# First attention's scores for each sequence on their own, and both of its products on plain float32 operands

### What does this kernel compute?

```python
q = lora_linear(x, wq, aq, bq, adapter_indices).reshape(B, Tt, H, D)
k = lora_linear(x, wk, ak, bk, adapter_indices).reshape(B, Tt, HKV, D)
v = lora_linear(x, wv, av, bv, adapter_indices).reshape(B, Tt, HKV, D)
q = apply_rope(q, positions, D, THETA)
k = apply_rope(k, positions, D, THETA)
qg = q.reshape(B, Tt, HKV, G, D)
logits = jnp.einsum('bqhgd,bkhd->bhgqk', qg, k) * scale
logits = jnp.where(mask, logits, jnp.finfo(logits.dtype).min)   # causal, 32 x 32 for each sequence
p = jax.nn.softmax(logits, axis=-1)
o = jnp.einsum('bhgqk,bkhd->bqhgd', p, v).reshape(B, Tt, H * D)
return lora_linear(o, wo, ao, bo, adapter_indices)
...
x = x + _L0_attn_ref(_L0_cond_ref(x, ...), ...)
x = x + _L0_ffn_ref(_L0_cond2_ref(x, ...), ...)
```

### Which lines change?

q and k after the rotation stay float32 in one tile each (k in two buffers) instead of going through ScalarE and GpSimd into hi and lo; the values and the probabilities likewise. The scores of a tile are four products, one for each sequence: 128 rows, that sequence's 32 keys as the weights and its 4 x 32 queries as the columns, each with its result on its own 32 partitions of one bank. VectorE turns them from there. The products with the values are one product of 32 rows for each sequence instead of three.

```diff
             def scores(s):
-                pe.wait_ge(qk_ok, s * 5 + 5)
+                pe.wait_ge(roped, s * 5 + 5)
                 for t in range(TILES):
-                    ins = three(att[:, t, :], (k_hi[:, tile(t)], k_lo[:, tile(t)]),
-                                (q_hi[:, :, tile(t)], q_lo[:, :, tile(t)]), True, True)
+                    for b in range(4):
+                        mine = slice(t * P + b * T, t * P + b * T + T)
+                        ins = nc.tensor.matmul(att[quarter(b), 0, tile(t)], k_f[s % 2][:, mine], q_f[:, :, mine],
+                                               start=True, stop=True)
                 ins.then_inc(s_full, 1)

             def values(s):
-                pe.wait_ge(p_ok, s + 1)
-                pe.wait_ge(s_evac, s * 4 + 4)
+                pe.wait_ge(pT_ok, s + 1)
+                pe.wait_ge(s_evac, s + 1)
                 taken(("vT", s))
                 for t in range(TILES):
                     heads = slice(t * GROUP, (t + 1) * GROUP)
-                    for i, (v, p) in enumerate(((v_hi, p_hi), (v_lo, p_hi), (v_hi, p_lo))):
-                        for b in range(4):
-                            ins = nc.tensor.matmul(att[:, b, tile(t)], v[quarter(b), t, :], p[quarter(b), heads, :],
-                                                   start=i == 0, stop=i == 2)
+                    for b in range(4):
+                        ins = nc.tensor.matmul(att[:, b, tile(t)], v_t[quarter(b), t, :], pT[quarter(b), heads, :],
+                                               start=True, stop=True)
                 ins.then_inc(pv_full, 1)
...
+            def turned_out(s):
+                name = "vT", s
+                copy(v_t[:, :, :], full(name)[:, :].rearrange("p (t d) -> p t d", t=TILES))\
+                    .then_inc(ring_free[USE[name][0]], 1)
...
-            def scores_out(s):
-                act.wait_ge(s_full, s + 1)
-                if s:
-                    act.wait_ge(sT_free, s)
-                for b in range(4):
-                    src = att[quarter(b), :, :].rearrange("p a (g t) -> p a g t", g=GROUP)
-                    copy(sT[quarter(b), :, :].rearrange("p (a g) t -> p a g t", a=TILES), src[:, :, :, quarter(b)])\
-                        .then_inc(s_evac, 1)
...
-                    dve.wait_ge(qk_ok, at - 1)
+                    dve.wait_ge(roped, at - 1)
...
-                tt(r_cos[:, half, :], r_cos[:, half, :], r_sin[:, half, :], ALU.add).then_inc(rope_sum, 1)
+                dst = k_f[s % 2][:, :] if which == "k" else q_f[:, int(which[1]), :]
+                tt(dst, r_cos[:, half, :], r_sin[:, half, :], ALU.add).then_inc(roped, 1)
...
-                dve.wait_ge(s_evac, s * 4 + 4)
-                nc.vector.transpose(sc[:, :, :], sT[:, :, :]).then_inc(sT_free, 1)
-                dve.wait_ge(sT_free, s + 1)
+                dve.wait_ge(s_full, s + 1)
+                turned = att[:, 0, :].rearrange("p (a t) -> p a t", t=T)
+                nc.vector.transpose(sc[:, :, :], turned).then_inc(s_evac, 1)
+                dve.wait_ge(s_evac, s + 1)
```

More of the change, by code:

```diff
@@ L251, in build @@
             roping = sb("roping", [P, 4, CT], of=first)
-            q_hi, q_lo = (sb(n, [P, GROUP, CT], F32R, first) for n in ("q_hi", "q_lo"))
-            v_hi, v_lo = (sb(n, [P, TILES, P], F32R, first) for n in ("v_hi", "v_lo"))
+            q_f = sb("q_f", [P, GROUP, CT], of=first)
+            v_t = sb("v_t", [P, TILES, P], of=first)
             h_hi, h_lo = (sb(n, [P, 4, CT], F32R, first) for n in ("h_hi", "h_lo"))
@@ L256, in build @@
             own = sb("own", [P, CHUNKS, CT], U8, first)
-            k_hi, k_lo = (sb(n, [P, CT], F32R, first) for n in ("k_hi", "k_lo"))
-            p_hi, p_lo = (sb(n, [P, TILES * GROUP, T], F32R, first) for n in ("p_hi", "p_lo"))
-            sT, sc, pT = (sb(n, [P, TILES * GROUP, T], of=first) for n in ("sT", "sc", "pT"))
+            k_f = [sb(f"k_f{i}", [P, CT], of=first) for i in range(2)]
+            sc, pT = (sb(n, [P, TILES * GROUP, T], of=first) for n in ("sc", "pT"))
             mask_u = sb("mask_u", [P, CHUNKS * TILES, T], U8, first)
@@ L294, in build @@
         ha_hi_ok, ha_ok, ho_f_ok, ho_hi_ok, ho_ok = sems("ha_hi_ok ha_ok ho_f_ok ho_hi_ok ho_ok")
-        rope_part, rope_sum, qk_hi_ok, qk_ok, v_hi_ok = sems("rope_part rope_sum qk_hi_ok qk_ok v_hi_ok")
-        s_full, s_evac, sT_free, sub_ok, exp_ok, pT_ok, p_hi_ok, p_ok, softening = sems(
-            "s_full s_evac sT_free sub_ok exp_ok pT_ok p_hi_ok p_ok softening")
+        rope_part, roped = sems("rope_part roped")
+        s_full, s_evac, sub_ok, exp_ok, pT_ok, softening = sems(
+            "s_full s_evac sub_ok exp_ok pT_ok softening")
         pv_full, o_hi_ok, o_ok = sems("pv_full o_hi_ok o_ok")
@@ L774, in hidden_o @@
                 copy(h_hi[:, 3, :], h_f[:, 0, :]).then_inc(ho_hi_ok, 1)
[L776 to L779, removed]
             def values_f(which, i):
@@ L810, in exponent @@
                 nc.scalar.activation(s, s, ACT.Exp, scale=scale).then_inc(exp_ok, 1)
-            def probs_hi(g, p, whole):
-                act.wait_ge(pT_ok, g + 1)
-                copy(p, whole).then_inc(p_hi_ok, 1)
             def step(s):
@@ L818, in step @@
                 ends = k == KVH - 1 and c < CHUNKS - 1
-                qk_out("k", s, k_hi[:, :])
                 refill("k", s)
-                if k == 0 and c:
-                    pass
                 values_f("v", s)
                 refill("v", s)
-                qk_out("q0", s, q_hi[:, 0, :])
                 refill("q0", s)
-                qk_out("q1", s, q_hi[:, 1, :])
                 if s:
@@ L830, in step @@
                 refill("q1", s)
-                qk_out("q2", s, q_hi[:, 2, :])
                 refill("q2", s)
-                qk_out("q3", s, q_hi[:, 3, :])
-                out = full(("vT", s))
-                copy(v_hi[:, :, :], out[:, :].rearrange("p (t d) -> p t d", t=TILES)).then_inc(v_hi_ok, 1)
+                turned_out(s)
                 refill("q3", s)
@@ L845, in step @@
                         hidden_a(i, c + 1)
-                scores_out(s)
                 exponent(s, sc[:, :, :], HD ** -0.5)
@@ L852, in step_end @@
                     refill("y1", s - 1)
-                probs_hi(s, p_hi[:, :, :], pT[:, :, :])
                 if s:
@@ L1105, in add_b @@
                     free(name, tt(y_acc[:, j, :], full(name)[:, :], y_acc[:, j, :], ALU.add))
[L1107 to L1111, removed]
             def wide(x):
@@ L1136, in softmax_second @@
                 nc.vector.transpose(turned, s).then_inc(pT_ok, 1)
-            def probs_lo(g, p, whole, hi):
-                dve.wait_ge(p_hi_ok, g + 1)
-                tt(p, whole, f(hi), ALU.subtract).then_inc(p_ok, 1)
             def step(s):
@@ L1150, in step @@
                 rope("q3", s)
-                values_lo(s)
                 if s == 0:
@@ L1171, in step @@
                     add_y("y2", s - 1)
-                probs_lo(s, p_lo[:, :, :], pT[:, :, :], p_hi[:, :, :])
                 if s < 2:
@@ L1340, in _ @@
                 step(s)
-            dve.wait_ge(qk_ok, STEPS * 5)
+            dve.wait_ge(roped, STEPS * 5)
             keys_out(0)
@@ L1401, in hidden_o @@
                 lo(h_lo[:, 3, :], h_f[:, 0, :], h_hi[:, 3, :]).then_inc(ho_ok, 1)
[L1403 to L1406, removed]
             def step(s):
@@ L1410, in step @@
                 ends = k == KVH - 1 and c < CHUNKS - 1
-                qk_lo("k", s, k_lo[:, :], k_hi[:, :])
                 refill("k", s)
@@ L1414, in step @@
                 for g in range(GROUP):
-                    qk_lo(f"q{g}", s, q_lo[:, g, :], q_hi[:, g, :])
                     refill(f"q{g}", s)
@@ L1483, in _ @@
                 step(s)
+            pool.wait_ge(roped, STEPS * 5)
             for x in v2_t:
```

### Where does the old version spend its time?

The page is one execution under the profiler, slowest core; times in us unless marked ns, Lnnn a source line. Parts: engine busy times, 40 slices in busy tenths (PEclk is TensorE's granted clock), DMA queues, the critical chain, the costliest instruction groups (busy, mean ns, idle before and its releaser), DMA issues.

```text
span 1854.4 us, 27612 instructions
## 1 busy us (share of the span) xinstructions
PE 1745.0 (94%) x10656; PEld 1429.6 (77%) x10656; DVE 1258.9 (68%) x1854; ACT 808.3 (44%) x1400; POOL 1011.0 (55%) x726
## 2 busy tenths in 40 slices
PE   6789999999999999999999999999987988989887
PEld 4568888878888887888888788888775777777765
DVE  3797767677776767677676767777666667565632
ACT  4335444443444444344434434444455565454531
POOL 6546655665666566565656656565534544436340
PEclk9889999999999999999999999999998999999989
DMA  5223332333333233333323333332233222233311
GB/s 174 64 63 91 90 96 77 89 102 95 91 90 96 75 90 100 98 91 89 95 73 94 92 105 91 85 96 74 80 97 102 79 69 74 67 119 88 106 43 46
DMA packets 77746, 163.98 MB, mean 88 GB/s; under 512 B 8880, under 2 KB 9136, under 8 KB 76720
## 3 DMA queue, kind: packets, MB, share of 16 engines
q1 hardware_dynamic: 77616, 162.21, 29.4%
HBM read 153.78 MB, written 8.39 MB: 87 GB/s over the span
## 4 chain that ended last, share of the span: by engine, by line
PE 77%; DVE 11%; ACT 3%; POOL 3%; issue 3%; DMA 2%; POOLq 0%; DVEq 0%; SPq 0%; ACTq 0%
PE ring L433 23%; PE ring L434 22%; PE ring L435 22%; PE att L505 2%; POOL w_lo L1375 2%; PE att L433 2%; PE att L435 2%; PE att L434 2%; ACT sT L724 1%; PE ring L470 1%; DMA raw<-in_stream 1%; DVE sc L1135 1%; PE att L569 1%; DVE sc L1118 1%; PE ring L580 1%
## 5 line engine op out<-in xcount | busy, mean ns | idle before, releaser
L1375 POOL TENSOR_TENSOR w_lo<-raw,w_hi 128x512 fp32r<-128x512 f32 (+1 forms) x472 | 697.7, 1493 | 362.0 <-ACT w_hi L724 361.7
L433 PE MATMUL ring<-act_hi,w_hi 128*128 128x512 f32 x1200 | 478.8, 399 | 25.7 <-POOL w_lo L1375 17.1
L434 PE MATMUL ring<-act_hi,w_lo 128*128 128x512 f32 x1200 | 471.9, 393 | 0.0
L435 PE MATMUL ring<-act_lo,w_hi 128*128 128x512 f32 x1200 | 471.3, 393 | 0.0
L724 ACT ACTIVATE w_hi<-raw 128x512 fp32r<-128x512 f32 (+1 forms) x472 | 309.0, 677 | 93.2 <-DMA raw<-in_stream 49.4
L1375 POOL TENSOR_TENSOR q_lo<-roping,q_hi 128x512 fp32r<-128x512 f32 x128 | 166.2, 1298 | 242.9 <-ACT q_hi L724 242.9
L433 PEld LDWEIGHTS ring<-act_hi,w_hi 128*128 128x128 f32 x1200 | 228.3, 190 | 78.1 <-issue 17.3
L433 PE MATMUL ring<-o_hi,w_hi 128*128 128x512 f32 x704 | 278.0, 395 | 9.8 <-DVE o_lo L1089 8.1
L434 PE MATMUL ring<-o_hi,w_lo 128*128 128x512 f32 x704 | 275.7, 392 | 0.0
L435 PE MATMUL ring<-o_lo,w_hi 128*128 128x512 f32 x704 | 275.7, 392 | 0.0
L724 ACT ACTIVATE q_hi<-roping 128x512 fp32r<-128x512 f32 x128 | 81.0, 633 | 425.3 <-DVE roping L1084 425.3
(11 more groups left out here) (113 smaller groups left out, 2266.2 us busy)
## 6 DMA issues: line engine op xcount, KB each, us to landing
raw<-in_stream SPq DMA_DIRECT2D x232, 320.0 KB, 2.9
raw<-in_stream SPq DMA_DIRECT2D x240, 256.0 KB, 2.6
raw<-in_xT SPq DMA_DIRECT2D x16, 256.0 KB, 2.9
y_T<-y_acc SPq DMA_DIRECT2D x4, 1024.0 KB, 4.8
raw<-y_T SPq DMA_DIRECT2D x16, 256.0 KB, 3.2
x<-in_xT SPq DMA_DIRECT2D x16, 256.0 KB, 3.7
out_T<-x SPq DMA_DIRECT2D x3, 1024.0 KB, 5.0
out_T<-x SPq DMA_DIRECT2D x4, 256.0 KB, 2.2
```

Source lines behind the costliest of these rows:

```text
L433: nc.tensor.matmul(out, w[0], x[0], start=start, stop=False)
L434: nc.tensor.matmul(out, w[1], x[0], start=False, stop=False)
L435: return nc.tensor.matmul(out, w[0], x[1], start=False, stop=stop)
L1375: return nc.gpsimd.tensor_tensor(out, whole, f(hi), ALU.subtract)
```

### What were the times without the change?

| | |
|---|---|
| time, median of 3 | 1856.25 us |
| the profiled execution's own time | 1856.18 us |
| its span | 1854.4 us |
| TensorE products (PE), busy | 1745.0 us, 94% |
| TensorE weight loads (PEld) | 1429.6 us, 77% |
| VectorE (DVE) | 1258.9 us, 68% |
| ScalarE (ACT) | 808.3 us, 44% |
| GpSimd (POOL) | 1011.0 us, 55% |
| chain that ended last | PE 77%, DVE 11%, ACT 3%, POOL 3% |

### What happened to the run time?

Run time went down by 4.0%.

The kernel after the change takes 1781.16 us (median of 4 runs, 1779.5 to 1782.66), against 1855.64 us before (median of 4): the ratio is 0.9597 (95% interval 0.9581 to 0.9614), 74.5 us less. The forecast was 1819 us with a range of 1788 to 1850: faster, as forecast, but by twice as much, and outside the range.

What follows compares the result with a forecast made beforehand. TensorE was taken to bound the first attention; scores falling from 2.78 to 1.43 us, less 0.2, save 1.15 us a step, 37 us in all, values nothing: 1819 us, range 1788 to 1850, faster at 0.78.

Steps and rivals of the forecast that it cites:

- TensorE bounds the first attention: First attention, 70 to 1330 us: TensorE sets the pace, busy 1240.9 of 1260 us, longest wait (o_lo) only 8.1 us.
- Four groups of columns overlap like four groups of rows: First attention's 16 new score products: four fill the array side by side, taking 1.43 us a step instead of 2.78.
- The price of the products: Plain float32 products of 128 columns, read from the second attention: 0.089 us each, four at a time on row groups.
- "Nothing gained" by the products with the values: First attention's 16 plain float32 products with the values: about 1.43 us a step against 1.49 for 48, no gain.
- 0.2 us for changing the division: Around the score products of each step: some 0.2 us lost for changing the array's division before and after.
- Faster loads of narrower weights, a few tens of us at the lower end: Score products with 32 columns of weights: narrower weights could load faster, giving the range's lower end a few tens of us.
- Nothing for the relieved engines: ScalarE, VectorE and GpSimd lose splits and score copies, but TensorE does not wait for them: counted as nothing.
- The way to the other side, no overlap and 1956 us: Column groups don't overlap: scores 5.7 us a step, 2.9 more plus 0.2, kernel near 1956 us; slower given 0.18.

### Why was the prediction half right?

**The main cause: TensorE's own time in each of the 32 steps fell by 1.88 us. 1.55 us of this by its rows is the scores, whose 16 float32 products run four at a time on four groups of 32 columns, and 0.39 us the products with the values, which are 32 records on TensorE instead of 48.** (A record is one entry of TensorE in the trace; a plain float32 product leaves two.) The scores took 2.76 us a step (597.06 to 599.82 on the chain) and take 1.01 plus 0.2 for changing the array's division; the products of probabilities and values went from 1.49 to 1.10. That is 1.94 by these rows against 1.88 measured from step to step (39.13 to 37.25), 60 of the 74.5 us in 32 steps. With the scores alone taken back to hi and lo parts the kernel took 1839.9 us, with the value products alone taken back 1798.1, against 1781.2 with both new and 1855.6 before: 58.8 and 17.0 us.

**TensorE bounds the first attention: right.** It was busy for 1240.9 of 1260 us there. With the passes that split q and k put back on ScalarE and GpSimd, their results unread, a step stayed at 37.25 us.

**Four groups of columns overlap like four groups of rows: right, but assumed.** The prediction had no row that showed it and said so. Issuing the same 16 products so that four in a row use the same columns stretched them from 1.01 to 2.39 us, and the kernel to 1822.3 us. The Trainium skill, TensorEngine Tiling (Array Packing), section Theoretical Speedup, gives up to 4x for a dimension of at most 32. The trace agrees: a product holds its group for 0.22 us in either order, 16 of them one after another would take about 3.5 us (an estimate), and four groups side by side took 1.01. The factor between the two orders is only 2.4 because in the slower one two groups still overlap most of the time.

**The price of the products: the step that failed.** The prediction read 0.089 us for a float32 product of 128 columns from the second attention, and so put 1.43 us for 16 into its sum, for the scores and for the values alike. They measured 1.01 and 1.10. The stretch that it read (1395.71 to 1398.56 us) ran at a mean granted clock of 0.63: 1.00 up to 1396.45 and then 0.50, the lower of TensorE's two levels, 1.2 GHz, after TensorE had stood idle for 2.04 us waiting for pT. Another pass of 64 such records in the same trace, at 1378.77 us after an idle time of 1.01, ran at 1.00 and took 1.86 us, 0.058 us a product; the 16 score products of the second attention took 1.17 us at 1.00 and 1.74 at 0.62. The Trainium skill, TensorE: Matmul & The Clock Gate, section What's actually happening, calls the throttled state the default and says that activity releases it. These two passes agree so far that the low stretch follows the longer wait. In the steps of the first attention the clock is 1.00, so the price at 1.00 was the one to take: 0.93 us for 16 products. With it the same sum would have come to about 1.65 us a step for the scores (2.78 less 0.93 and 0.2) and 0.56 for the values (1.49 less 0.93), 71 us in all and 1785 us (an estimate). That would have lain near the 1781 measured partly by luck: blocks of 16 took somewhat more than 0.93 us, and the gain at the start and the borders was not in the sum.

**"Nothing gained" by the products with the values: wrong, by the same row.** The prediction set a price at clock 0.63 (1.43 us for 32 records) against a price at clock 1.00 (1.49 for 48). Measured at 1.00 they are 1.10 and 1.49: 0.39 us a step, 12.5 us in all, and 17.0 us with that part alone undone.

**0.2 us for changing the division: right.** The product after the scores holds 0.43 us on the chain instead of 0.23. The Trainium skill, TensorEngine Tiling (Array Packing), section Key Properties, says that a change of the tiling mode drains the engine; the trace agrees with 0.2 us on the way back to the whole array.

**Faster loads of narrower weights, a few tens of us at the lower end: not seen in that size.** The loads are shorter, 106 to 111 ns for 32 columns against 181 to 187 for 128, but 16 products with the narrow ones took 1.01 us and 16 with the wide ones 1.10. Even if all of this came from the loads, it would be 3 us in 32 steps.

**Nothing for the relieved engines: right for the steps, wrong for the start and the borders.** Outside the steps the kernel gained 14 of the 74.5 us. Before, the first scores waited 5.99 us for GpSimd's last q_lo, a low part of q that no longer exists, and began at 59.93 us; now they begin at 52.2. With the passes for q and k back, and TensorE not waiting for them, the kernel took 7.1 us more, about half of the 14. How the other half divides between the wait for q_lo and the remaining passes no run shows.

**The way to the other side, no overlap and 1956 us: too large as well.** It used the same slow price, 0.357 us for a product alone in its group, where 0.22 was measured: without any overlap the scores would have taken about 3.5 us a step (an estimate) and not 5.7. With the 0.2 that is about 30 us more than before in 32 steps, where the prediction counted 100. With four products in a row on the same columns, mostly two groups at work at once, the kernel was still 34.6 us faster than the kernel before (ratio 0.981, interval 0.9796 to 0.9825).

### What carries over to other kernels?

Before a duration is read from one stage and used in another, read the granted clock of both stretches: 64 records of the same form differ by a factor of 1.5 in one trace. Where only the blocks on a diagonal of a product are wanted, four products with 32 columns of weights each, issued so that neighbours lie on different columns, can beat three split products over the whole width, even on plain float32 operands; the order of the two loops alone was worth 41 us of 1781 here. Passes taken from engines that nothing waits for in the steady steps still count where the pipeline fills: 7.1 us here.

### What was not expected of the hardware?

- How many column groups work at once hangs on the order of issue alone: 16 products took 1.01 us when neighbours use different columns and 2.39 when four in a row use the same, though a product holds its own group for 0.22 us in both.
- 16 float32 products over 32 rows and 128 columns of weights take 1.10 us, over 128 rows and 32 columns of weights 1.01: at the same clock the two ways of dividing the array are nearly equal here.
